# A second buffer for the self-attention stack, its rows loaded in two steps, and new orders on every engine

## The diff under test

The self-attention stack gets two buffers, the cross-attention stack keeps one. The 12 DMAs of a tile's stack stay 12, but four of them (the rows of the high parts alone, both halves) are now issued by SyncE as soon as `h` is done, and each mixed half is four: SyncE has 8 of 12, ScalarE 4 of 12. Waits on earlier readers of the stack stand in SyncE's list. The broadcast load of the bias rows is cut in two, the weight and input loads and the setup products come in another order, the calls of all five engines are reordered, the PSUM banks are dealt anew, and some waits move with them. No product is added or left out.

```diff
-NB = {'cw': 4, 'vaug_s': 3, 'vaug_c': 4, 'xres_s': 2, 'xres_c': 4, 'x3t': 1}
+NB = {'stack_s': 2, 'stack_c': 1, 'cw': 4, 'vaug_s': 3, 'vaug_c': 4, 'xres_s': 2, 'xres_c': 4, 'x3t': 1}
 SETUP = {
-    "pe": ("cm_sqk", "nb_sqk", "nb_cq", "cm_cq", "nb_sv", "cm_sv", "fold1", "fold2", "bf1m"),
+    "pe": ("cm_sqk", "nb_sv", "cm_sv", "nb_sqk", "fold1", "fold2", "nb_cq", "cm_cq", "bf1m"),
...
-        stack_t = {c: sb(f"stack_t_{c}", [P, 2, 2, G, P], F32R) for c in "sc"}
+        stack_t = {c: ring(f"stack_t_{c}", [P, 2, 2, G, P], NB["stack_" + c], F32R) for c in "sc"}
+        def stack(c, t):
+            return stack_t[c][t % NB["stack_" + c]]
...
+            def l_bq_(t):
+                sp.dma_start(bias_rows[:, 0:2, :].rearrange("p a n -> p (a n)"), d["rows"][0:2 * E].partition_broadcast(P)).then_inc(ld["bq"], 16)
             def l_bias_(t):
-                sp.dma_start(bias_rows[:, :, :].rearrange("p a n -> p (a n)"), d["rows"].partition_broadcast(P)).then_inc(ld["bias"], 16)
+                sp.dma_start(bias_rows[:, 2:, :].rearrange("p a n -> p (a n)"), d["rows"][2 * E:].partition_broadcast(P)).then_inc(ld["bias"], 16)
...
-            def stacks(c, half, t, landed):
-                for x in (2 * half, 2 * half + 1):
-                    for part, of in enumerate((slice(0, 4, 2), slice(1, 3), slice(0, 4, 3))):
-                        sp.dma_start(stack_t[c][part:P:4, :, half, 2 * (x % 2):2 * (x % 2) + 2, :].rearrange("p a g q -> p a (g q)").bitcast(F32),
-                                     parts[c][32 * x:32 * x + 32, of, :].bitcast(F32)).then_inc(landed[t % 2], 16)
+            def high_rows(c, t, landed):
+                for x in range(4):
+                    sp.dma_start(stack(c, t)[0:P:4, :, x // 2, 2 * (x % 2):2 * (x % 2) + 2, :].rearrange("p a g q -> p a (g q)").bitcast(F32),
+                                 parts[c][32 * x:32 * x + 32, 0:4:2, :].bitcast(F32)).then_inc(landed, 16)
+            def sdas_(t):
+                sp.wait_ge(s["h_s"], t + 1)
+                high_rows("s", t, sd_sa)
+            def mixed_rows(c, half, t, landed):
+                for x in (2 * half, 2 * half + 1):
+                    for part, of in ((1, slice(1, 3)), (2, slice(0, 4, 3))):
+                        sp.dma_start(stack(c, t)[part:P:4, :, half, 2 * (x % 2):2 * (x % 2) + 2, :].rearrange("p a g q -> p a (g q)").bitcast(F32),
+                                     parts[c][32 * x:32 * x + 32, of, :].bitcast(F32)).then_inc(landed, 16)
             def sds0_(t):
                 sp.wait_ge(s["l_s"], t + 1)
-                if t >= 1:
-                    sp.wait_ge(s["p2s0"], t)
-                stacks("s", 0, t, sd_s0)
+                mixed_rows("s", 0, t, sd_s0)
...
-            l_wqk_(0); l_par_(0); l_bias_(0); ldx_(1); l_wc_(0); l_cst_(0); ldx_(3); l_vb_(0); ldx_(0); ldxt_(0)
-            ldx_(2); l_wo_(0); sp.wait_ge(ld["wqk"], 16); l_wv_(0); l_ext_(0); ldc_(6); l_wf2_(0); l_wt2_(0)
+            ldxt_(1); l_wqk_(0); l_par_(0); ldxt_(0); l_cst_(0); l_wt1_(0); l_wv_(0); l_wf2_(0); ldxt_(2); l_wt2_(0)
+            l_ext_(0); ldx_(0); l_vb_(0); ldx_(2); l_bias_(0); l_wo_(0); l_bq_(0); sp.wait_ge(*setup("ext"))
...
+            sds1_(1); ldxt_(5); zds_(0); sp.wait_ge(s["p2s0"], 1); sds0_(2); sp.wait_ge(s["p2s1"], 1); sdas_(2)
...
 @block.tensor
             def p1s0_(t):
-                pe.wait_ge(sd_s0[t % 2], 96 * (t // 2 + 1))
-                scores("s", 0, False, False)
+                pe.wait_ge(sd_s0, 64 * (t + 1))
+                pe.wait_ge(sd_sa, 64 * (t + 1))
+                scores("s", t, 0, False, False)
...
-            kvc_(0); pe.wait_ge(s["v_s"], 1); pe.wait_ge(s["addqk"], 1); trs_(0); pe.wait_ge(ld["wf1"], 16)
-            pe.wait_ge(*setup("b_out")); bf1m_(0); p1s0_(0); pe.wait_ge(s["v_c"], 1); qk_(1); p1s1_(0); vs_(1)
+            bf1m_(0); pe.wait_ge(*setup("lo_ckv")); pe.wait_ge(s["ct_lo"], 1); kvc_(0); trs_(0)
+            pe.wait_ge(*setup("b_f1")); vs_(1); pe.wait_ge(s["v_s"], 2); qk_(1); pe.wait_ge(s["v_c"], 1)
+            vcw_(0); pe.wait_ge(s["ct_lo"], 2); vcw_(1); kvc_(1); pe.wait_ge(s["l_s"], 1); qk_(2)
+            pe.wait_ge(s["addqk"], 2); trs_(1); pe.wait_ge(s["ct_lo"], 3); pe.wait_ge(s["v_c"], 2); vcw_(2)
+            pe.wait_ge(s["tqk"], 3); vs_(2); p1s0_(0); p1s1_(0); pe.wait_ge(s["xt_lo"], 4); qk_(3)
+            trs_(2); p1s0_(1); pe.wait_ge(s["maxs1"], 1); p1s1_(1); pe.wait_ge(s["maxs0"], 2)
...
 @block.scalar
-            def stacks(c, half, t, landed):
-            def sds1_(t):
-                stacks("s", 1, t, sd_s1)
+            def mixed_rows(c, half, t, landed):   # as on SyncE, four DMAs
+            def sds1_(t):
+                act.wait_ge(s["l_s"], t + 1)
+                mixed_rows("s", 1, t, sd_s1)
             def h_s_(t):
                 act.wait_ge(s["trs"], t + 1)
+                if t >= 1:
+                    act.wait_ge(sd_s1, 64 * t)
```

More of the change, by code:

```diff
@@ L168, in bank @@
             return (A0, A1, B0)[int(BANK_OF[use][t])]
-        ld = {k: sem(f"ld_{k}") for k in ("cst", "par", "wqk", "wv", "wc", "wt2", "wt1", "wf1", "wf2", "bias", "vb", "wo", "ext", "rows")}
+        ld = {k: sem(f"ld_{k}") for k in ("cst", "par", "wqk", "wv", "wc", "wt2", "wt1", "wf1", "wf2", "bq", "bias", "vb", "wo", "ext", "rows")}
         ld_x = [sem(f"ld_x{i}") for i in range(R)]
@@ L175, in build @@
         st_o = [sem(f"st_o{i}") for i in range(2)]
-        zd_s, zd_c = [[sem(f"zd_{c}{i}") for i in range(2)] for c in "sc"]
-        sd_s0, sd_s1, sd_c0, sd_c1 = [[sem(f"sd_{c}{i}") for i in range(2)] for c in ("s0_", "s1_", "c0_", "c1_")]
+        zd_s, zd_c = [sem(f"zd_{c}") for c in "sc"]
+        sd_sa, sd_s0, sd_s1, sd_ca, sd_c0, sd_c1 = [sem(f"sd_{c}") for c in ("sa", "s0", "s1", "ca", "c0", "c1")]
         names = (
@@ L255, in l_rows_ @@
                 for i, c in enumerate("sc"):
-                    for qk in range(2):
-                        sp.dma_start(stack_t[c][3:P:4, qk, :, :, :].rearrange("p h g q -> p (h g) q").bitcast(F32),
-                                     extra[:, 2 * i + qk, :].unsqueeze(1).broadcast_to([2 * HD, PAIRS, P]).bitcast(F32)).then_inc(ld["rows"], 16)
+                    for tile in stack_t[c]:
+                        for qk in range(2):
+                            sp.dma_start(tile[3:P:4, qk, :, :, :].rearrange("p h g q -> p (h g) q").bitcast(F32),
+                                         extra[:, 2 * i + qk, :].unsqueeze(1).broadcast_to([2 * HD, PAIRS, P]).bitcast(F32)).then_inc(ld["rows"], 16)
             def ldx_(t):
@@ L300, in max_rows @@
                 for i in range(G):
-                    sp.dma_start(stack_t[c][MX:P:D64, 0, :, :, 32 * i:32 * i + 32].rearrange("p h g q -> p (h g) q").bitcast(F32),
-                                 zt[c][32 * i:32 * i + 2, :, :]).then_inc(landed[t % 2], 16)
+                    sp.dma_start(stack(c, t)[MX:P:D64, 0, :, :, 32 * i:32 * i + 32].rearrange("p h g q -> p (h g) q").bitcast(F32),
+                                 zt[c][32 * i:32 * i + 2, :, :]).then_inc(landed, 16)
             def zds_(t):
@@ L328, in _ @@
-            zdc_(15); store_(12); store_(13); store_(14); store_(15)
+            ldxt_(1); l_wqk_(0); l_par_(0); ldxt_(0); l_cst_(0); l_wt1_(0); l_wv_(0); l_wf2_(0); ldxt_(2); l_wt2_(0)
+            l_ext_(0); ldx_(0); l_vb_(0); ldx_(2); l_bias_(0); l_wo_(0); l_bq_(0); sp.wait_ge(*setup("ext"))
+            l_rows_(0); l_wc_(0); ldc_(6); sp.wait_ge(*setup("lo_sv")); l_wf1_(0); sp.wait_ge(*setup("nb_cq"))
+            ldc_(0); ldx_(4); sp.wait_ge(*setup("cm_cq")); ldc_(2); ldc_(4); ldc_(1); ldc_(3); ldx_(1); ldc_(5)
@@ L409, in diagonal_mask, with scores @@
                 return mm
-            def scores(c, half, turned, last):
+            def scores(c, t, half, turned, last):
                 for g in range(G):
@@ L415, in scores @@
                         rows, r = slice(D64 * side, D64 * side + (D64 if turned else MX)), 2 * half + side
-                        a, b = [stack_t[c][rows, i, half, g, :] for i in ((1, 0) if turned else (0, 1))]
+                        a, b = [stack(c, t)[rows, i, half, g, :] for i in ((1, 0) if turned else (0, 1))]
                         mm = pe.matmul(sc[:, r, g * P:(g + 1) * P], a, b, start=(g == 0), stop=(last and g == G - 1),
@@ L703, in _ @@
-            trf_(15); pe.wait_ge(s["fatt_t"], 15); fy_(14); fs_(15); trfa_(15); fy0_(15)
-            pe.wait_ge(s["fatt_t"], 16); fy_(15)
+            pe.wait_ge(*setup("reps")); pe.wait_ge(ld["wqk"], 16); cm_sqk_(0); pe.wait_ge(ld["wv"], 16)
+            nb_sv_(0); cm_sv_(0); pe.wait_ge(*setup("hi_sqk")); nb_sqk_(0)
+            pe.wait_ge(*setup("b_sv")); fold1_(0); pe.wait_ge(*setup("vbt")); pe.wait_ge(ld["wo"], 32)
+            fold2_(0); qk_(0); pe.wait_ge(ld["wc"], 16); nb_cq_(0); pe.wait_ge(*setup("b_out")); cm_cq_(0)
@@ new lines, in _ @@
+            pe.wait_ge(s["expc0"], 2); p1s0_(6); pe.wait_ge(s["v_s"], 8); pvc0_(1); pvc1_(1); y_s_(4)
```

(132 more changed lines are left out.)

554 lines of the change are left out of this document (247 added, 307 removed), and 20 rows, old and new, of tables (BANK_OF, names).

## What the kernel has to compute

```python
h = ln(x, ln1);  q, k, v = h @ sa_wq + sa_bq, h @ sa_wk + sa_bk, h @ sa_wv + sa_bv      # 16 heads of 16
q, k = rope(q * scale), rope(k);  x = x + softmax(causal(q @ k.T)) @ v @ sa_wo + sa_bo
h = ln(x, ln2);  q = rope((h @ ca_wq + ca_bq) * scale);  k = rope(y @ ca_wk + ca_bk);  v = y @ ca_wv + ca_bv
x = x + softmax(q @ k.T) @ v @ ca_wo + ca_bo
x = x + gelu(ln(x, ln3) @ fc1_w + fc1_b) @ fc2_w + fc2_b
t = softmax(x @ y.T) @ y                                                                 # one head of 256
out = tanh(concat([x, t]) @ trans_W + trans_b) + x
```

## The kernel as it stood

| | |
|---|---|
| time, median of 3 runs | 545.49 us (544.68 to 547.34) |
| profiled execution's own time | 549.83 us |
| its span, slowest core (spans of the 8 cores) | 548.0 us (531.0 to 548.0) |
| mean granted TensorE clock on that core | 0.903 |
| TensorE busy (matmuls) | 467.4 us, 85% |
| VectorE / ScalarE / GpSimd busy | 357.4 / 259.1 / 154.5 us |
| share of the chain that ended last: TensorE, VectorE, ScalarE | 34%, 16%, 13% |
| the same: issuing of DMAs by ScalarE, by SyncE; DMA in flight | 11%, 8%, 6% |

### One profiled run, no edit

The page is one execution under the profiler, slowest core; times in us unless marked ns, Lnnn a source line. Parts: engine busy times, 40 slices in busy tenths (PEclk is TensorE's granted clock), DMA queues, the critical chain, the costliest instruction groups (busy, mean ns, idle before and its releaser), DMA issues.

```text
span 548.0 us, 11188 instructions; the slowest of 8 cores (531.0 to 548.0 us)
## 1 busy us (share of the span) xinstructions
PE 467.4 (85%) x4408; PEld 379.7 (69%) x4408; DVE 357.4 (65%) x734; ACT 259.1 (47%) x478; POOL 154.5 (28%) x248
## 2 busy tenths in 40 slices
PE   3666978878799989899989989989898999869784
PEld 2455756666588777787778767877786778758573
DVE  3785476777775859667977787777756675734320
ACT  0223221223248644855395529542945466354543
POOL 0443051223223243315421533143312312311201
PEclk9795688789959999999999999998968899998898
DMA  7951213332405050404141414131312220220000
GB/s 220 322 152 31 68 48 99 79 79 69 117 22 126 17 145 17 127 21 126 41 121 28 129 37 99 32 96 50 78 41 60 69 69 12 59 67 2 16 5 21
DMA packets 45557, 41.31 MB, mean 75 GB/s; under 512 B 9888, under 2 KB 44064, under 8 KB 45120
## 3 DMA queue, kind: packets, MB, share of 16 engines
q1 hardware_dynamic: 30144, 28.00, 18.9%
q10 hardware_dynamic: 15360, 12.60, 9.4%
HBM read 12.51 MB, written 2.10 MB: 27 GB/s over the span
## 4 chain that ended last, share of the span: by engine, by line
PE 34%; DVE 16%; ACT 13%; ACTq 11%; issue 10%; SPq 8%; DMA 6%; POOL 3%; POOLq 0%; DVEq 0%
ACTq L1159 11%; PE sc L417 6%; SPq L279 5%; PE A L390 3%; PE A L391 3%; PE A L392 3%; ACT pt_c L1144 3%; DVE z_s L822 2%; PE C L390 2%; DMA stack_t_s<-parts_s 2%; DVE z_c L822 2%; ACT L1151 2%; DMA tqk<-in_ext 2%; ACT hid_x L1151 2%; PE C L391 2%
## 5 line engine op out<-in xcount | busy, mean ns | idle before, releaser
L417 PE MATMUL sc<-stack_t_s 64*128 64x128 f32 (+1 forms) x512 | 46.0, 302 | 6.4 <-DMA stack_t_s<-parts_s 6.1
L417 PEld LDWEIGHTS sc<-stack_t_s 64*128 64x128 f32 (+1 forms) x512 | 37.0, 204 | 18.6 <-issue 9.5
L417 PEld LDWEIGHTS sc<-stack_t_c 64*128 64x128 f32 (+1 forms) x512 | 34.9, 195 | 20.4 <-issue 16.1
L417 PE MATMUL sc<-stack_t_c 64*128 64x128 f32 (+1 forms) x512 | 43.5, 293 | 5.2 <-DMA stack_t_c<-parts_c 4.8
L822 DVE TENSOR_REDUCE z_s<-sc 128x8 fp32r<-128x1024 f32 x32 | 39.0, 1220 | 13.1 <-PE sc L406 13.0
L822 DVE TENSOR_REDUCE z_c<-sc 128x8 fp32r<-128x1024 f32 x32 | 38.9, 1214 | 10.1 <-PE sc L417 10.0
L1144 ACT ACTIVATE pt_s<-sc 128x1024 f32<-128x1024 f32 x32 | 32.3, 1023 | 22.8 <-PE sc L406 22.7
L1144 ACT ACTIVATE pt_c<-sc 128x1024 f32<-128x1024 f32 x32 | 32.4, 1027 | 11.4 <-PE sc L417 6.8
L1332 POOL TENSOR_TENSOR qkf_s<-tqk,consts 128x512 f32<-128x512 f32 x16 | 20.8, 1299 | 53.1 <-DVE tqk L808 36.2
L1332 POOL TENSOR_TENSOR qkf_c<-tqc,consts 128x256 f32<-128x256 f32 x16 | 13.6, 850 | 66.2 <-DVE tqc L808 66.1
L1338 POOL TENSOR_TENSOR rstd<-rstd,mhalf 128x1 f32<-128x1 f32 x48 | 29.5, 615 | 3.8
(11 more groups left out here) (283 smaller groups left out, 1413.2 us busy)
## 6 DMA issues: line engine op xcount, KB each, us to landing
stack_t_s<-parts_s ACTq DMA_DIRECT2D x96, 64.0 KB, 2.2
stack_t_s<-parts_s SPq DMA_DIRECT2D x96, 64.0 KB, 2.2
stack_t_c<-parts_c SPq DMA_DIRECT2D x96, 64.0 KB, 2.2
stack_t_c<-parts_c ACTq DMA_DIRECT2D x96, 64.0 KB, 2.3
rows_in<-in_x SPq DMA_DIRECT2D x16, 128.0 KB, 2.6
xt_f<-in_x_t SPq DMA_DIRECT2D x16, 128.0 KB, 2.3
rows_in<-in_ctx_t SPq DMA_DIRECT2D x16, 128.0 KB, 2.3
out<-o_out SPq DMA_DIRECT2D x16, 128.0 KB, 2.0
```

The source lines that it names most:

```text
L417: mm = pe.matmul(sc[:, r, g * P:(g + 1) * P], a, b, start=(g == 0), stop=(last and g == G - 1), skip_group_check=True)
```

## On the chip

Faster: a run takes 4.4% less time than it did.

The changed kernel takes 521.76 us (median of 4 runs, 518.89 to 525.32) against 546.01 us for the kernel before in the same session. The ratio is 0.9562, 95% interval 0.9481 to 0.9643: it is 24.3 us faster, and the forecast was 532.5 us.

A forecast was written before the change was run, and what follows sets the result against it. TensorE was taken to bound the kernel from about 120 us on. From 545.5 us, 5 us (stack waits), 4 us (ScalarE's queue) and 4 us (the start) were taken off, giving 532.5 us, range 517 to 550 us.

The forecast's parts named there:

- The stack waits: TensorE's idle time for stack DMAs, 6.1 + 4.8 us: second buffer and early high rows together take 5 us off.
- ScalarE's queue: ScalarE's DMA issues: four fewer per tile free 42 us over 16 tiles; a tenth, 4 us, counted as gain.
- The start: First 80 us: new loads and setup put projections of tiles 1 and 2 before first scores; 4 of 26.4 idle us off.
- The rival: SyncE's in-order list takes 64 issues, so maxima rows come late: 565 us, or about 558; chance of slower 0.18.

## Review

### Why the prediction was right in direction and half as large as the gain

The main cause is a pair: new lists of calls that need ScalarE's results on time, and a queue of ScalarE that holds four DMA issues per stack instead of six. Together they took the kernel from 546.0 to 521.8 us. With the new lists and six issues, the kernel took 567.0 us. With two of these six issued just as late, but by SyncE, the time was 0.953 of that of the kernel before, as with the whole change (0.956), so it is the queue and not the arrival of the data. On cores 0 to 3 the gain is 15.7 us less idle time of TensorE (7.7 us of it waits for DMAs, 5.9 us for VectorE, 2.3 us for ScalarE) and 7.0 us shorter matmuls. On the old lists the parts give nothing: a second buffer alone 543.9 us against 544.4 us, the whole filling scheme for self-attention 548.9 us against 549.1 us, and for both attentions 572.9 us against 546.4 us. Of the many moves in the lists only the order of the loads and the grouping of the GELUs were tried apart; which of the others carry the rest stays open.

- **Direction and range held.** 532.5 us were forecast, with 517 to 550 as the range and 0.70 for faster; 521.8 us were measured. The gain was put at 13 us and is 24.3 us. All 13 us were idle time of TensorE, and on cores 0 to 3 15.7 us of idle time went; that these lie so near is in part luck, as the terms below show.
- **The stack waits: right in kind.** Of 10.9 us that TensorE waited for stack DMAs, 5 were taken off; 7.9 us went on the slowest core, 5.8 us on average over the cores. But the second buffer, to which part of it was given, is worth nothing by itself on the old lists, though it took 3.9 us off these waits.
- **ScalarE's queue was mis-sized, and this step failed.** The prediction worked out 42 us less issuing on ScalarE and took a tenth of it, 4 us, because ScalarE has slack (its busy share is 47%). There is no such fixed share. Under the new lists, giving the issues back costs 45 us; on the old ones, 32 issues fewer on ScalarE and 32 more on SyncE gained nothing; and from before to after TensorE's waits for ScalarE fell by only 2.3 us, so the relief shows less as a gain than as a loss that it keeps away. The busy share hides two things. Issuing isn't counted as busy, and its place matters: where the issues stood between two exponentials that TensorE waits for, six issues held ScalarE 4.25 us instead of 2.92, and TensorE idled 1.62 us instead of 0.53. A like amount elsewhere is cheap: 16 table loads, 20.5 us of ScalarE between GELUs, cost about 5 us, which isn't clear of noise.
- **The clock was left out of the sum.** The prediction saw a granted clock of 0.66 from 40 to 80 us and counted idle time alone. The same matmuls became 7.0 us shorter on the die of cores 0 to 3, whose clock went from 0.931 to 0.940. With six issues per stack on ScalarE the clock of cores 4 to 7 was 0.898 instead of 0.943, and of the 41.5 us by which that die was longer, 21.8 were longer matmuls and 19.7 idle time. At one place, on core 4, TensorE idled 1.62 us, the clock of the stretch of 8 us around it was 0.60 after 1.00 in the stretch before, and eight products took 1.11 us where they take 0.66; five of the eight cores idled 1.4 to 1.6 us there too, and their eight products took 0.66 us. The Trainium skill, "TensorE: Matmul & The Clock Gate", section "What's actually happening", says that throttled is the default state and activity releases it; the trace agrees in kind, with a clock of 0.60 in the stretch that holds the gap and 1.00 in the one before.
- **The start was too small.** 4 us of idle time were taken off for it. TensorE's idle time in the first 80 us went from 26.4 to 22.9 us on the slowest core and from 27.3 to 23.6 us on average, as forecast. But the lead goes on growing behind it, from 5.3 us at 80 us to 13.9 us at 120 us on average, where the clock was 0.96 instead of 0.83. The low clock that the prediction saw from 40 to 80 us was not the place: it went from 0.66 to 0.81 on the slowest core, but on cores 0 to 3 it was 0.76 before and after. With the loads back in the old order the kernel took 531.3 us, so about 10 us hang on loads and lists that fit each other.
- **Table loads were not seen.** 18 of 39 are gone, 23 us of ScalarE. Putting 16 back gave 526.9 us. The Trainium skill, "ScalarE: Activation LUTs", section "What ACT_TABLE_LOAD costs", gives 1283 ns for the load itself; every row of loads here has 1283 ns.
- **The rival was real on the old lists, by another way.** The prediction named SyncE's list as the way to the slower side, with rows of maxima that come late, at 558 to 565 us. The new filling on the old orders took 572.9 us, and with cross-attention left alone 548.9 us. But it was the rows of the stack that came late there (TensorE waited 20.9 us for them on average over the cores, 9.3 us before), and those of maxima cost 0.3 us at most. In the new lists each of SyncE's waits for second scores stands elsewhere, and the slower side didn't come. How little room they leave, one wait shows: high rows held until the low part is there, for both attentions, cost 27 to 30 us (549.3 us), and there TensorE did wait for rows of maxima, 13.2 us on the slowest core.

These prices overlap and can't be added: 45, 27 to 30, 10 and 5 us are together more than the 24.3 us of the whole change, since each is paid on lists laid out for the other parts. What the new orders are worth with one stack buffer was not tried: in them the first scores of tile 1 stand ahead of the second scores of tile 0, which one buffer can't serve.

### What to carry to other kernels

In a kernel like this one, with TensorE 85% busy, look for the DMA issues that stand in the list of an engine between two results that TensorE waits for, and move them to a list where nothing urgent stands behind them; the engine's busy share (47% here) leaves their price out. Parts of such a change don't carry their own share: try them on the lists they are meant for. A wait that is moved into an in-order list delays all that stands behind it, so count these and not only what the wait guards.

### What was not expected of the hardware

A small idle gap can cost more than itself. In the run with six issues, eight products behind a wait of 1.62 us took 1.11 us instead of 0.66, and the loss in slower matmuls (21.8 us) was as large as that in idle time (19.7 us). Not every gap does this: at that same place the clock fell on three of the eight cores only. Between 200 and 480 us, over the eight cores, the kernel after had 67 gaps of 0.8 us or more that began at the full clock, and 20 of them were followed within 3 us by a fall to half of it; with six issues it was 54 of 76.

Sending two thirds of the 12 DMAs of a stack (64 KB each) through one queue did not slow their landing: the median from issue to landing was 2.2 us for SyncE's, with 128 of them per attention as with 96.
